# Cross attention's scores from two products a piece of keys: low halves of keys in the other pair's 64 rows

### What does this kernel compute?

```python
# 8 batches, 64 queries, 1601 keys of 512, 16 heads of 32; the rest of the layer follows it
q = _split_heads(layernorm(x) @ WQ_w.T + WQ_b)
k = _split_heads(ctx_1024 @ WK_w.T + WK_b)
v = _split_heads(ctx_1024 @ WV_w.T + WV_b)
scores = jnp.einsum('bhqd,bhkd->bhqk', q, k) / jnp.sqrt(jnp.float32(D_K))
scores = jnp.where(mask == 0, jnp.float32(1e-09), scores)
attn = jax.nn.softmax(scores, axis=-1)
out = jnp.einsum('bhqk,bhkd->bhqd', attn, v)
x = x + out.transpose(0, 2, 1, 3).reshape(Q.shape[0], -1, D_MODEL) @ WO_w.T + WO_b
...   # then self attention and a mixture of experts
```

### What was edited?

The high half of a chunk of keys was one tile of 128 rows, the low half another. Now tile `u` of `kT` belongs to pair `u` of the chunk: its own 64 rows hold the pair's high half, the other 64 rows its low half. The high queries are written to both 64-row halves, so that one product over 128 rows gives high by high plus high by low; a product over the pair's 64 rows gives low by high. Each eviction of keys becomes two of 64 rows, on ScalarE and on VectorE, and ScalarE writes the high queries with eight instructions for four.

```diff
                 def queries(b):                                   # ScalarE
                     act.wait_ge(q_in, 16 * b + 16)
-                    for h in range(4):
-                        nc.scalar.activation(q_s[:, 0, h::4, :], q_raw[:], ACT.Copy,
-                                             scale=const[:, C_HEAD32 + h:C_HEAD32 + h + 1]).then_inc(q_hi, 1)
+                    for u in range(2):
+                        rows = slice(u * 64, u * 64 + 64)
+                        for h in range(2):
+                            for half in range(2):
+                                last = nc.scalar.activation(
+                                    q_s[half * 64:half * 64 + 64, 0, 2 * u + h::4, :], q_raw[rows], ACT.Copy,
+                                    scale=const[rows, C_HEAD32 + 2 * u + h:C_HEAD32 + 2 * u + h + 1])
+                            last.then_inc(q_hi, 1)
                 def keys(bank, c, j):                             # ScalarE
-                    nc.scalar.activation(kT[:, c % 2, 0, j * KC:(j + 1) * KC], bank[:, 0:KC], ACT.Identity,
-                                         bias=bias_k[:, c:c + 1]).then_inc(job_hi, 1)
+                    for u in range(2):
+                        rows = slice(u * 64, u * 64 + 64)
+                        last = nc.scalar.activation(kT[rows, c % 2, u, j * KC:(j + 1) * KC], bank[rows, 0:KC], ACT.Identity,
+                                                    bias=bias_k[rows, c:c + 1])
+                    last.then_inc(job_hi, 1)
...
                 def queries(b):                                   # VectorE
                     for h in range(4):
+                        rows = slice(h // 2 * 64, h // 2 * 64 + 64)
                         dve.wait_ge(q_hi, 4 * b + h + 1)
                         last = nc.vector.scalar_tensor_tensor(
-                            out=q_s[:, 1, h::4, :], in0=q_raw[:], scalar=const[:, C_HEAD32 + h:C_HEAD32 + h + 1],
-                            in1=q_s[:, 0, h::4, :], op0=ALU.mult, op1=ALU.subtract)
+                            out=q_s[rows, 1, h::4, :], in0=q_raw[rows], scalar=const[rows, C_HEAD32 + h:C_HEAD32 + h + 1],
+                            in1=q_s[rows, 0, h::4, :], op0=ALU.mult, op1=ALU.subtract)
...
                 def keys(bank, c, j):                             # VectorE
                     cols = slice(j * KC, (j + 1) * KC)
-                    low(kT[:, c % 2, 1, cols], bank[:, 0:KC], kT[:, c % 2, 0, cols], bias_k[:, c:c + 1]).then_inc(job_lo, 1)
+                    for u in range(2):
+                        rows, other = (slice(w * 64, w * 64 + 64) for w in (u, 1 - u))
+                        last = low(kT[other, c % 2, u, cols], bank[rows, 0:KC], kT[rows, c % 2, u, cols], bias_k[rows, c:c + 1])
+                    last.then_inc(job_lo, 1)
...
                 def pair_scores(p):                               # TensorE
                     for j in range(NC):
-                        last = three(ps_s[:, j, 0:KC], lambda i: q_s[:, i, 2 * p:2 * p + 2, :].rearrange("p h s -> p (h s)"),
-                                     lambda i: kT[:, p // 2 % 2, i, j * KC:(j + 1) * KC], True, True)
+                        rows = slice(p % 2 * 64, p % 2 * 64 + 64)
+                        keys_j = kT[:, p // 2 % 2, p % 2, j * KC:(j + 1) * KC]
+                        nc.tensor.matmul(ps_s[:, j, 0:KC], q_s[rows, 1, 2 * p:2 * p + 2, :].rearrange("p h s -> p (h s)"),
+                                         keys_j[rows], start=True, stop=False)
+                        last = nc.tensor.matmul(ps_s[:, j, 0:KC], q_s[:, 0, 2 * p:2 * p + 2, :].rearrange("p h s -> p (h s)"),
+                                                keys_j, start=False, stop=True)
                     last.then_inc(scores, 1)
```

### What does the profiler show before the change?

How to read it: one execution, slowest core, us unless ns; L and a number is a source line. 1 busy time by engine, 2 the same in 40 slices (tenths; PEclk the granted TensorE clock), 3 DMA queues, 4 the chain that set the end, 5 groups by cost and what they waited for, 6 DMA issues and landing times. The chain is left out here.

```text
span 1551.1 us, 30685 instructions
## 1 busy us (share of the span) xinstructions
PE 1375.2 (89%) x12426; PEld 908.6 (59%) x12426; DVE 1028.8 (66%) x1613; ACT 768.3 (50%) x1134; POOL 113.9 (7%) x53
## 2 busy tenths in 40 slices
PE   6999998999998998999999985895946679999995
PEld 3456556566465465565565563464724477888884
DVE  4558568468478377487487482534466788999982
ACT  3346346346355355265364352620113467888882
POOL 0001000000010010010010000000100101111210
PEclk9999999999999999999999997995578779999998
DMA  7300300300300300300300005097011459999991
GB/s 240 101 1 23 94 1 23 93 23 1 93 22 1 93 23 1 93 23 5 89 23 5 1 1 217 0 217 137 1 34 51 181 206 345 367 369 366 372 327 41
DMA packets 93280, 166.89 MB, mean 108 GB/s; under 512 B 16720, under 2 KB 51152, under 8 KB 93008
## 3 DMA queue, kind: packets, MB, share of 16 engines
q1 hardware_dynamic: 90304, 157.32, 30.4%
q0 software_dynamic: 2848, 7.60, 2.6%
HBM read 149.18 MB, written 16.78 MB: 107 GB/s over the span
## 5 line engine op out<-in xcount | busy, mean ns | idle before, releaser
L642 PE MATMUL x_ring<-wv_s,ctx_s 128*128 128x512 f16 (+1 forms) x1248 | 276.6, 379 | 2.2 <-DVE x_probT L524 2.2
L642 PE MATMUL x_ring<-ctx_s,wk_s 128*128 128x402 f16 x1536 | 271.6, 333 | 4.0 <-DVE ctx_s L122 2.4
L1477 DVE SCALAR_TENSOR_TENSOR e_w<-e_raw,e_w 128x2048 f16<-128x2048 f32 x90 | 204.3, 2287 | 27.8 <-ACT e_w L1473 27.8
L642 PEld LDWEIGHTS x_ring<-ctx_s,wk_s 128*128 128x128 f16 x1536 | 150.0, 98 | 109.6 <-DVE ctx_s L122 2.8
L642 PEld LDWEIGHTS x_ring<-wv_s,ctx_s 128*128 128x128 f16 (+1 forms) x1248 | 121.4, 99 | 140.2 <-DVE x_probT L524 3.7
L524 DVE SCALAR_TENSOR_TENSOR x_probT<-x_ring,x_probT 128x512 f16<-128x512 f32 (+1 forms) x256 | 144.3, 585 | 57.9 <-ACT x_probT L486 57.1
L524 DVE SCALAR_TENSOR_TENSOR x_v<-x_ring,x_v 128x512 f16<-128x512 f32 (+1 forms) x104 | 71.9, 691 | 164.2 <-ACT x_v L449 164.2
L1473 ACT ACTIVATE e_w<-e_raw 128x2048 f16<-128x2048 f32 x90 | 169.4, 1902 | 0.0
L1685 PE MATMUL e_ps<-e_outT,e_w 128*128 128x128 f16 x2880 | 165.4, 220 | 2.6 <-DVE e_w L1477 1.4
L1685 PEld LDWEIGHTS e_ps<-e_outT,e_w 128*128 128x128 f16 x2880 | 163.3, 99 | 3.3 <-DVE e_w L1477 1.6
L710 PE MATMUL x_ring<-const,x_prob 128*128 128x128 f32 (+1 forms) x832 | 139.4, 284 | 24.8 <-ACT x_prob L453 15.3
(11 more groups left out here) (251 smaller groups left out, 1389.8 us busy)
## 6 DMA issues: line engine op xcount, KB each, us to landing
e_raw<-in_w SPq DMA_DIRECT2D x90, 1024.0 KB, 7.2
ctx_raw<-in_ctxT SPq DMA_DIRECT2D x32, 804.0 KB, 6.6
x_mask_raw<-in_mask SPq DMA_DIRECT2D x16, 400.2 KB, 9.4
scratch_k_rel<-p_x SPq DMA_DIRECT2D x8, 256.0 KB, 3.3
scratch_k_rel<-p_attnT SPq DMA_DIRECT2D x8, 256.0 KB, 4.8
scratch_q_rel<-p_x SPq DMA_DIRECT2D x8, 256.0 KB, 5.7
scratch_q_rel<-p_attnT SPq DMA_DIRECT2D x8, 256.0 KB, 4.5
k_rel<-scratch_k_rel POOLq DMA_DIRECT2D x2, 1024.0 KB, 14.3
```

Of the source, the lines that this page charges most:

```text
L642: last = nc.tensor.matmul(out, a(i), b(j), start=(start and n == 0), stop=(stop and n == 2))
L1477: self.nc.vector.scalar_tensor_tensor(out=self.part(n, 1), in0=self.raw[:, n % RAW], scalar=W_SCALE, in1=self.part(n, 0), op0=ALU.mult, op ...
```

### What were the times without the change?

| | before |
|---|---|
| median of 3 runs | 1556.56 us (1556.1 to 1558.41) |
| the profiled execution, its own time | 1552.86 us |
| its span, first to last instruction | 1551.1 us |
| PE, DVE, ACT busy, share of the span | 89%, 66%, 50% |
| mean granted TensorE clock (1 is full) | 0.942 |
| 196 to 346 us: PE, DVE, ACT busy of 150 us | 144.61, 99.29, 72.94 us; clock 1.00 |
| 476 to 486 us: PE, DVE, ACT busy of 10 us | 8.83, 9.14, 6.19 us; clock 1.00 |

### What did the forecast say?

It took a loop through TensorE, ScalarE and VectorE to set most pairs' period; 3 x 0.5 + 3 x 0.3 + 1.4 - 0.74 = 3.1 us a batch, some 20 us over eight. It named 1574 us, between 1545 and 1596.

### Faster or slower?

Change in run time: +7.4%.

The kernel with the change takes 1679.61 us (median of 4 runs, 1658.04 to 1685.07) against 1556.33 us before: 1.0744 times the time, 95% interval 1.0644 to 1.0844, or 123 us more between the medians. The forecast was 1574 us. Of the four runs the one of 1685.07 us counts as slow and is left out of the ratio; the other three took 1658.04, 1679.48 and 1679.74 us, at mean granted clocks of 0.926, 0.909 and 0.905 over the span.

The account below looks back on a forecast made before the run.

Parts of the forecast that it names:

- Its sum of some 20 us: Whole kernel: 3.1 us longer a batch, by eight batches, less at the ends, some 20 us more.
- 1.2 us a pair: Pairs 4 to 6: two pieces' evictions add 1.2 us on VectorE, against 0.74 us saved; some 0.5 us longer.
- 1.15 us less some slack elsewhere: Pairs where TensorE leads: latency behind the second piece grows 1.15 us, against 0.74 us saved and slack; 0.3 us longer.
- ScalarE's longer half to be hidden: Pairs 4 to 6: only VectorE's added 1.2 us was counted, not ScalarE's 0.55 us more per piece of keys.
- the other side of the sum: Scores on TensorE: four of twelve products a pair removed, 0.74 us saved, 47 us of TensorE's work over 64 pairs.
- a loop through three engines sets the period: Most cross-attention pairs: the last two transpose groups wait for ScalarE's high, then VectorE's low half of keys; 0.61 us in pair 4.
- pair 7, for which the forecast had 1.4 us: Pair 7: ScalarE's queries double, 1.7 us more ahead of the keys; about 1.4 us longer.
- The term put at nothing: TensorE's granted clock in cross attention: the prediction does not mention it and gives it no time.

### Why was the prediction wrong?

It named the right side and, for most of the loss, the right mechanism, and was short by 106 us. (Its sum of some 20 us over 1556.6 gives 1577; it named 1574.)

The main cause is the one it forecast: evictions of keys in two halves. Splitting them alone, with everything else as before, took the kernel from 1556 to 1637 us, 81 of the 123 us. An eviction of 64 rows takes as long as one of 128 (590 ns on ScalarE for 593, 636 ns on VectorE for 634), the transposes that need the bank next wait for it, and TensorE's wait for the low halves of keys grew from 4.2 us (7 times, one pair in a batch) to 67.4 us (91 times) in that run. The forecast put 1.2 us a pair on this where VectorE sets the pace and 1.15 us less some slack elsewhere, worked out from single rows; pairs 2 to 7 (of 0 to 7 in a batch) showed 1.06 to 1.37 us. Pair 0, where a batch ends and the next begins, was counted among those with slack and took 2.2 us more, in four batches at a lower clock. The forecast also took ScalarE's longer half to be hidden in the pairs where VectorE has no gap; with ScalarE's evictions alone split, those pairs lengthened too, and the kernel took 1589.7 us, 33 us more.

The step that failed first of all is the other side of the sum, "four of twelve score products a pair, 0.74 us saved", 47 us taken off. It failed twice.

First, there was nothing saved. Score products of 64 and of 128 rows alternate, and each starts 0.275 us after the one before instead of 0.17 us: eight take 2.2 us, as long as the twelve. With both products over 128 rows the same eight take 1.5 us and the kernel 1650.4 us, 29 us less than the change (the two intervals just touch; 22.5 us of it show in the times of pairs). With only one of the three old products cut to 64 rows the kernel before became slower, 1583.8 us. The Trainium skill, "TensorEngine Tiling (Array Packing)", section "Key Properties", says "Changing tiling mode (not just tile) drains the TensorE"; the traces agree that such a change takes time, and put about 0.1 us on each at 402 columns and full clock. The rows of before could not show it: its products all had 128 rows, or 65.

Second, little of a saving reaches the end. With two products of 128 rows and whole evictions, the price left out, the kernel took 1552.3 us, 4 us less. In five of eight pairs, and most of a sixth, TensorE's shorter products only lengthened its next wait (1.16 us for 0.48 us in pair 6); the rest, some 12 us, was mostly lost again to a lower clock. Behind split evictions a little more comes out: with both products over 128 rows and the clock at 1.00, pairs 1, 2, 3 and 5 take 0.68, 0.68, 0.29 and 0.56 us less than with the split evictions alone, some 16 of 47 us. The forecast itself said that a loop through three engines sets the period, and then subtracted TensorE's 0.74 us from it in every pair.

Two more terms failed: one was small, the other was put at nothing. The small one is pair 7, for which the forecast had 1.4 us. The queries' eight evictions take 4.17 us where four took 1.71 us, 2.5 us more and not 1.7. Between split evictions alone and the kernels that also have the longer queries, pair 7 goes from 11.87 us to 13.9 us at a clock of 1.00 (the change with filler products), about 2 us more, and it took 10.50 us before: 3.4 us in all.

The term put at nothing is TensorE's clock. In cross attention the granted clock was 0.91 to 0.96 in windows of 150 and 200 us, 1.00 before, with stretches at 1.2 GHz in which score products start 0.45 us apart. It fell in pairs 7 and 0 of nearly every batch and in pair 3 or 4 of six. Ahead of one fall in pair 7 TensorE had waited 0.58 and 0.66 us for keys, ahead of the next, in pair 0, 1.23 and 0.66 us. Pair 3 takes 10.47 us at a clock of 1.00 and 12.09 us at 0.86. The times of pairs 0, 3, 4 and 7 in each batch, less their times at 1.00 (for pairs 0 and 7 those of the kernel with filler, 23.63 and 13.89 us), add up to some 29 us, an estimate. With filler products put ahead of two of the waits of a pair the clock was 0.97 to 0.99, and the median 1661.9 us for 1679.6, though the intervals of the two overlap. The Trainium skill, "TensorE: Matmul & The Clock Gate", section "Part 1: The HAM clock gate", calls the lower clock the default and says that activity releases it; the filler's result agrees.

By themselves the parts of the change brought the clock down little: split evictions alone in pair 0 of four batches, two products alone mostly in pair 6 of four, each with 0.98 to 1.00 over windows of 150 us. The 64-row product alone, which lengthens TensorE's work, kept 1.00. The change with products of 128 rows ran at 0.93 to 0.97. How much of the fall each part causes in the change itself was not tried.

So the ladder of medians is 1556 us, plus 81 for the split evictions, plus 13 for the longer queries and the lower clock less what two products for three give back, plus 29 for alternating row counts: 1680 us. By the times of pairs in the profiled executions, the 13 are about 14 for the queries, less 16 given back by the products, less 9 that the one execution was shorter behind cross attention, which no run explains; some 24 are then left for the lower clock. These are estimates. Of the last step 22.5 us lie in cross attention, of 31.2 us between the two profiled executions.

### What carries over to other kernels?

Halving the rows of an eviction did not shorten it here (590 ns for 593): cost such a split as a second full instruction on every engine in the chain, and look for the wait that sits behind that chain. Before work is taken off the busiest engine, leave it out without paying the price: here a run with two products showed 4 us where the count of products promised 47. Then ask what the longer waits do to TensorE's clock, and read a pair's time at either clock from the batches of one trace. When products of different row counts stand next to each other, read their start-to-start times, and pad with zeros to one row count if they stretch.

### What did the runs show of the hardware?

- A change between a 64-row and a 128-row product put a gap of 0.18 us ahead of the weight load at full clock; products of 402 columns went from 0.17 to 0.275 us start to start, at half clock they start 0.45 us apart, and 0.335 us with both products over 128 rows.
- Added products did not make the kernel slower (1661.9 us for 1679.6, intervals overlapping): nine of 110 columns ahead of two waits a pair raised the granted clock of cross attention from between 0.91 and 0.96 to between 0.97 and 0.99.
- Four queries' evictions of 128 rows took 1.71 us, eight of 64 rows 4.17 us. One takes as long as the other (496 and 505 ns); of the four, each started 0.40 us after the one before and overlapped it, of the eight 0.52 us after, without overlap. Why was not tried. The groups of 200 to 950 us, before and after (busy us, mean ns of one):

```profile
L440 ACT ACTIVATE x_q_s<-x_q_raw,const 128x256 f16<-128x256 f32 x24 | 10.2, 496 | 0.2
```

```profile
L443 ACT ACTIVATE x_q_s<-x_q_raw,const 64x256 f16<-64x256 f32 x48 | 24.3, 505 | 0.9
```
